# Expert tiles that add their gated rows to the output in DRAM, in place of a last phase that combines them

## The diff under test

Scattered rows grow from 256 to 272 columns: behind the 256 features stand the token's number and its eight gates. Rows of a tile are gathered in pairs, by one indirect DMA of 128 pairs. VectorE picks each row's gate for the tile's expert, keeps the token number, and multiplies the tile's result by the gate as it leaves PSUM. The main loop stores its sum to `out` itself, and two indirect DMAs a tile, with an accumulating add, add the 256 gated rows to their tokens' rows of `out`. The two scatters of a tile wait until both of the tile before have landed, since two tiles can hold the same token. Rows that fill up a tile point to 256 spare rows behind the output. `ydram`, `base` and the last phase are gone.

```diff
+ROW = D + 16
+NUMBER, GATES = D, D + 1
...
-            pool.wait_ge(scattered.sem, scattered.before(groups))
-            for i in range(tiles):
+            def load_rows(i):
                 if i >= 2:
                     pool.wait_ge(r_turned.sem, r_turned.at(i - 2, 0))
+                    pool.wait_ge(r_kept.sem, r_kept.at(i - 2, 0))
+                pool.indirect_dma_start(r_in[i % 2].rearrange("p h d -> p (h d)").bitcast(I32), None, pair_rows,
+                                        bass.IndirectOffsetOnAxis(ridx[:, i:i + 1], 0))\
+                    .then_inc(r_loaded[i % 2].by(0), 16)
+
+            def add_rows(i):
+                pool.wait_ge(r_out.sem, r_out.at(i, 0))
+                if i:
+                    pool.wait_ge(r_added[(i - 1) % 2].sem, r_added[(i - 1) % 2].at((i - 1) // 2, 1))
                 for h_ in range(2):
-                    pool.indirect_dma_start(r_in[i % 2][:, h_, :].bitcast(I32), None, slot_rows[:, :],
-                                            bass.IndirectOffsetOnAxis(ridx[:, h_, i:i + 1], 0))\
-                        .then_inc(r_loaded[i % 2].by(h_), 16)
-            pool.wait_ge(tables_made, 2)
-            for p_ in range(2):
-                pool.wait_ge(r_stored[p_].sem, r_stored[p_].before(tiles // 2))
-            for i in range(groups):
-                if i >= 2:
-                    pool.wait_ge(combined.sem, combined.at(i - 2, 0))
-                for c in range(2 * SEQS):
-                    n = i * 2 * SEQS + c
-                    pool.indirect_dma_start(c_y[i % 2][:, c, :], None, ydram[:, :],
-                                            bass.IndirectOffsetOnAxis(yidx[:, n:n + 1], 0))\
-                        .then_inc(y_loaded[i % 2].by(c), 16)
+                    pool.indirect_dma_start(out_rows, bass.IndirectOffsetOnAxis(r_number[:, 2 * i + h_:2 * i + h_ + 1], 0),
+                                            r_y[i % 2][:, h_, :], None, compute_op=ALU.add)\
+                        .then_inc(r_added[i % 2].by(h_), 16)
+            load_rows(0)
+            load_rows(1)
+            pool.wait_ge(base_stored.sem, base_stored.before(groups + 1))
+            pool.wait_ge(tail_rows, 16)
+            for i in range(2, tiles):
+                load_rows(i)
+                if i >= 4:
+                    add_rows(i - 4)
+            for i in range(tiles - 4, tiles):
+                add_rows(i)
...
+            def keep_numbers(i, ih, par):
+                dve.wait_ge(r_loaded[par].sem, r_loaded[par].at(ih, 0))
+                if par or i is not par:
+                    dve.wait_ge(r_kept.sem, r_kept.before(i))
+                dve.tensor_tensor(r_gates[:, :, :], r_in[par][:, :, GATES:GATES + E],
+                                  tile_is[:, bass.ds(i * E, E)].unsqueeze(1).to_broadcast([P, 2, E]), ALU.mult)\
+                    .then_inc(rows_step, 1)
+                dve.tensor_copy(r_number[:, bass.ds(i * 2, 2)], r_in[par][:, :, NUMBER].bitcast(I32))
+                dve.wait_ge(rows_step, i + 1)
+                dve.tensor_reduce(r_gate[:, bass.ds(i * 2, 2)], r_gates[:, :, :], AX, ALU.add)\
+                    .then_inc(r_kept.by(0), 1)
             def expert_out(i, ih, par):
                 dve.wait_ge(r_sums.sem, r_sums.at(i, 0))
+                dve.wait_ge(r_kept.sem, r_kept.at(i, 0))
                 if i is not par:
-                    dve.wait_ge(r_stored[par].sem, r_stored[par].before(ih))
-                dve.tensor_copy(r_y[par], ps[:, R_Y + par, :].rearrange("p (h d) -> p h d", h=2))\
-                    .then_inc(r_out.by(0), 1)
+                    dve.wait_ge(r_added[par].sem, r_added[par].before(ih))
+                for h_ in range(2):
+                    ins = dve.tensor_scalar(r_y[par][:, h_, :], ps[:, R_Y + par, h_ * D:(h_ + 1) * D],
+                                            r_gate[:, bass.ds(i * 2 + h_, 1)], None, ALU.mult)
+                ins.then_inc(r_out.by(0), 1)
...
-            for i in range(groups):
-                par, ih = i % 2, i // 2
-                dve.wait_ge(b_loaded[par].sem, b_loaded[par].at(ih, "base"))
-                dve.wait_ge(y_loaded[par].sem, y_loaded[par].at(ih, 2 * SEQS - 1))
...
-    out = nc.dram_tensor("out", v["x"].shape, F32, kind="ExternalOutput").ap()
+    out = nc.dram_tensor("out", (v["x"].shape[0] + 2, P, D), F32, kind="ExternalOutput").ap()
```

More of the change, by code:

```diff
@@ L105, in build @@
     assert seqs * P <= CAP - TILE and tiles % 2 == 0
-    base_rows = nc.dram_tensor("base", (groups, P, SEQS, D), F32, kind="Internal").ap()
-    slot_rows = nc.dram_tensor("slot_rows", (E * CAP + E * TILE, D), I32, kind="Internal").ap()
-    ydram = nc.dram_tensor("ydram", (tiles * TILE, D), F32, kind="Internal").ap()
+    slot_rows = nc.dram_tensor("slot_rows", (E * CAP + E * TILE, ROW), I32, kind="Internal").ap()
     experts_w = nc.dram_tensor("experts_w", (2, P, 2 * EXPERTS), F16, kind="Internal").ap()
@@ L164, in build @@
         xn = sb("xn", [P, SEQS, D], F32)
-        xd = sb("xd", [P, SEQS, D], F32)
+        xd = sb("xd", [P, SEQS, ROW], F32)
         XT = [sb(f"XT_{h}", [P, KT, TOK], F16) for h in "hl"]
@@ L187, in build @@
         sig = sb("sig", [P, SEQS, E], F32)
-        gates = sb("gates", [P, SEQS, E], F32)
         chosen = sb("chosen", [P, 2, SEQS, E], F32)
@@ L194, in build @@
         slot2 = sb("slot2", [P, 2, SEQS, E], F32)
-        gate2 = sb("gate2", [P, 2, SEQS, E], F32)
         slot_f = sb("slot_f", [P, 2 * SEQS], F32)
         slot_i = sb("slot_i", [P, 2 * SEQS], I32)
[L198 to L201, removed]
+        number = sb("number", [P, SEQS], F32)
+        number_i = sb("number_i", [P, SEQS], I32)
+        tile_is = hid[:, 0:tiles * E]
+        r_number = hid[:, 2048:2048 + 2 * tiles].bitcast(I32)
+        r_gate = hid[:, 3072:3072 + 2 * tiles]
+        r_gates = sb("r_gates", [P, 2, E], F32)
         tile_no = sb("tile_no", [P, tiles], F32)
@@ L204, in build @@
         row0 = sb("row0", [P, tiles], F32)
-        past = sb("past", [P, max(tiles, groups * 2 * SEQS)], F32)
+        past = sb("past", [P, tiles], F32)
         tile_e = sb("tile_e", [P, tiles], F32)
         expert = sb("expert", [P, tiles], I32)
-        ridx = sb("ridx", [P, 2, tiles], I32)
+        ridx = sb("ridx", [P, tiles], I32)
         pad_f = sb("pad_f", [P, 2, E], F32)
@@ L213, in build @@
         first_row = sb("first_row", [P, E], F32)
-        zeros = sb("zeros", [P, D], F32)
+        spare = sb("spare", [P, 2, ROW], F32)
         before16 = sb("before16", [P, P], F16)
@@ L295, in build @@
         tail_step = sem("tail_step")
+        rows_step = sem("rows_step")
         x_loaded = signal("x_loaded", ["x"], 16)
@@ L337, in build @@
         lg_tanh = signal("lg_tanh", range(1))
-        gates_ready = signal("gates_ready", range(1))
         tok_ready = signal("tok_ready", range(1))
@@ L354, in build @@
         dispatched = signal("dispatched", range(1))
-        combined_first = signal("combined_first", range(1))
         slots_ready = signal("slots_ready", range(1))
@@ L362, in build @@
         experts_loaded = sem("experts_loaded")
-        r_loaded = [signal(f"rows_loaded{p_}", range(2), 16) for p_ in range(2)]
+        r_loaded = [signal(f"rows_loaded{p_}", range(1), 16) for p_ in range(2)]
         r_turned = signal("rows_turned", range(1))
@@ L368, in build @@
         r_sums, r_out = signal("experts_sums", range(1)), signal("experts_out", range(1))
[L369 to L373, removed]
+        r_kept = signal("row_numbers_kept", range(1))
+        r_added = [signal(f"experts_added{p_}", range(2), 16) for p_ in range(2)]
+        tail_rows = sem("tail_rows")
         def w(part, name, t, lo_, n, m=P):
@@ L384, in build @@
         xg = a["x"].rearrange("(g s) t d -> g t s d", s=SEQS)
-        og = out.rearrange("(g s) t d -> g t s d", s=SEQS)
+        og = out[0:seqs, :, :].rearrange("(g s) t d -> g t s d", s=SEQS)
+        out_rows = out.rearrange("b t d -> (b t) d")
+        pair_rows = slot_rows.rearrange("(n h) d -> n (h d)", h=2)
         cg = a["ctx"].rearrange("(g s) t d -> g t s d", s=SEQS)
@@ L391, in build @@
         EW = QF
-        r_in = [xa[:, 2 * p_:2 * p_ + 2, :] for p_ in range(2)]
+        r_in = [KF[p_].bitcast(F32)[:, 0:2 * ROW].rearrange("p (h d) -> p h d", h=2) for p_ in range(2)]
         r_xt = [[XD[h_][:, :, p_ * TILE:(p_ + 1) * TILE] for h_ in range(2)] for p_ in range(2)]
@@ L397, in build @@
         R_T, R_H, R_Y = 0, 2, 4
-        yg = ydram.rearrange("(i h p) d -> i p h d", h=2, p=P)
-        c_base = [xa, xb]
-        c_y = [KF[p_].bitcast(F32).rearrange("p (n d) -> p n d", d=D) for p_ in range(2)]
         block = ctx.enter_context(nc.Block())
@@ L518, in run_turn @@
                     sp.wait_ge(summed.sem, summed.at(i - 1, 1))
-                    sp.dma_start(base_rows[i - 1], x_out[:, :, :]).then_inc(base_stored.sem, 16)
+                    sp.dma_start(og[i - 1], x_out[:, :, :]).then_inc(base_stored.sem, 16)
             sp.wait_ge(stacks_cleared, 3)
```

(104 more changed lines are left out.)

## The computation

```python
x = x + jnp.tanh(g_xattn[0]) * _L0_xattn_ref(_layernorm(x), ctx_1024, ctx_1024, mask_Bx1xSxS2_ik1)
x = x + jnp.tanh(g_ffn[0]) * _L0_ffn_ref(_layernorm(x), ...)       # top-1 of 8 small experts
x = x + jnp.tanh(g_xattn[1]) * _L1_xattn_ref(_layernorm(x), ctx_1024, mask_BxS2_ik0, ...)
x = x + jnp.tanh(g_ffn[1]) * _L1_ffn_ref(_layernorm(x), ...)

def _L1_ffn_ref(x, router_w, router_bias, sw1, sw3, sw2, ew1, ew2):
    xf = x.reshape(-1, C)
    shared_out = jax.nn.silu(xf @ sw1) * (xf @ sw3) @ sw2
    s = jax.nn.sigmoid(xf @ router_w.T)
    _, topk_idx = jax.lax.top_k(s + router_bias, TOP_K)            # 2 of 8
    s_sel = jnp.take_along_axis(s, topk_idx, axis=1)
    denom = s_sel.sum(axis=1, keepdims=True)
    gates = jnp.where(denom > 1e-09, s_sel / (denom + 1e-09), 1.0 / TOP_K)
    comb = jnp.einsum('nke,nk->ne', one_hot(topk_idx), gates)
    h = jax.nn.gelu(jnp.einsum('nd,edh->neh', xf, ew1), approximate=False)
    y = jnp.einsum('neh,ehd->ned', h, ew2)
    routed_out = jnp.einsum('ned,ne->nd', y, comb)
    return shared_out + routed_out
```

## The kernel as it stood

| | |
|---|---|
| median of three runs | 5084.85 us |
| profiled execution, its own time | 5077.78 us |
| span of the profile | 5076.0 us |
| PE (TensorE) busy | 3674.4 us (72%) |
| DVE (VectorE) busy | 2855.5 us (56%) |
| ACT (ScalarE) busy | 2247.3 us (44%) |
| POOL (GpSimd) busy | 3239.7 us (64%) |
| DMA | 395.13 MB, mean 78 GB/s |

### Its profile

How to read it: one execution, slowest core, us unless ns; L and a number is a source line. 1 busy time by engine, 2 the same in 40 slices (tenths; PEclk the granted TensorE clock), 3 DMA queues, 4 the chain that set the end, 5 groups by cost and what they waited for, 6 DMA issues and landing times. The chain is left out here.

```text
span 5076.0 us, 117155 instructions
## 1 busy us (share of the span) xinstructions
PE 3674.4 (72%) x40080; PEld 2738.1 (54%) x40081; DVE 2855.5 (56%) x7972; ACT 2247.3 (44%) x3903; POOL 3239.7 (64%) x3480
## 2 busy tenths in 40 slices
PE   0777777777777787787777878777777765999200
PEld 0555555555555555555555555555555544777200
DVE  2565556666665666566665656666665545555333
ACT  1454444444444454454444444444444433555100
POOL 3566666666666666666666666666666655555676
PEclk9898888888888888888888888888888987999655
DMA  3222222222222222222222222222222104444566
GB/s 128 54 60 59 59 58 58 59 57 60 59 59 58 58 60 60 59 58 58 58 58 58 58 58 59 61 59 59 60 58 56 31 26 159 147 147 148 176 200 194
DMA packets 281920, 395.13 MB, mean 78 GB/s; under 512 B 63527, under 2 KB 188221, under 8 KB 280381
## 3 DMA queue, kind: packets, MB, share of 16 engines
q1 hardware_dynamic: 243004, 283.16, 20.0%
q0 software_dynamic: 38400, 104.91, 6.8%
HBM read 157.15 MB, written 111.15 MB: 53 GB/s over the span
## 5 line engine op out<-in xcount | busy, mean ns | idle before, releaser
L624 POOL TENSOR_TENSOR prob<-prob 128x512 f16<-128x512 f32 x1024 | 1201.1, 1184 | 265.0 <-ACT prob L1145 263.1
L1395 DVE TENSOR_REDUCE negmax<-ps 128x4 bf16<-128x512 f32 x1024 | 703.1, 687 | 629.4 <-PE ps L780 597.4
L1143 ACT ACTIVATE prob<-ps,lnP 128x512 f32<-128x512 f32 x1024 | 700.5, 684 | 416.9 <-PE ps L807 416.1
L1145 ACT ACTIVATE prob<-ps,lnP 128x512 f16<-128x512 f32 x1024 | 704.4, 688 | 0.0
L780 PE MATMUL ps<-key_stack,query_stack 128*128 128x128 f16 x4096 | 437.4, 235 | 107.7 <-DMA query_stack<-Q_h 92.0
L825 PE MATMUL ps<-V_h,prob 128*128 128x17 f16 x8192 | 473.5, 173 | 28.8 <-DVE att L1383 17.9
L825 PEld LDWEIGHTS ps<-V_h,prob 128*128 128x128 f16 x8192 | 428.5, 98 | 97.0 <-issue 51.6
L804 PE MATMUL ps<-mT,pick 128*128 128x128 bf16 x4096 | 439.7, 235 | 34.9 <-DVE mT L1400 19.7
L807 PE MATMUL ps<-query_stack,key_stack 128*128 128x256 f16 x2048 | 433.7, 297 | 0.0
L632 POOL TENSOR_TENSOR x_after_c<-att,x_after_b 128x256 f32<-128x256 f32 x128 | 93.0, 727 | 510.4 <-DVE att L1383 510.4
L647 POOL TENSOR_TENSOR hid<-hid 128x256 f16<-128x256 f32 x256 | 172.7, 675 | 375.4 <-ACT hid L1174 371.9
(11 more groups left out here) (278 smaller groups left out, 10368.3 us busy)
## 6 DMA issues: line engine op xcount, KB each, us to landing
ydram<-x_ln SPq DMA_DIRECT2D x136, 256.0 KB
query_stack<-Q_h SPq DMA_DIRECT2D x1024, 32.0 KB, 2.0
x_ln<-in_x SPq DMA_DIRECT2D x32, 512.0 KB, 3.8
ctx_in<-in_ctx SPq DMA_DIRECT2D x32, 512.0 KB, 3.9
query_stack<-Q_l SPq DMA_DIRECT2D x512, 32.0 KB, 2.0
key_stack<-CT_h SPq DMA_DIRECT2D x256, 64.0 KB, 2.0
x_in<-in_x SPq DMA_DIRECT2D x32, 512.0 KB, 4.1
key_stack<-K_h SPq DMA_DIRECT2D x256, 64.0 KB
```

Source lines behind the costliest of these rows:

```text
L624: pool.tensor_tensor(PL[:, v % 4, :], P32[:, v % 4, :], PH[:, v % 4, :], ALU.subtract)\
L1143: act.activation(P32[:, v % 4, :], src, ACT.Exp, bias=lnP[:, :], scale=scale)\
L1145: act.activation(PH[:, v % 4, :], src, ACT.Exp, bias=lnP[:, :], scale=scale)\
L1395: dve.tensor_reduce(negmax[:, k % 2, 4 * r:4 * r + 4], ps[:, SQ, :].rearrange("p (c k) -> p c k", c=4), AX, ALU.max, negate=True).then_inc ...
```

## A guess before measuring

The prediction took the chain of scatters, not TensorE, to bound the expert stage at 4.85 us a tile: 4248 us without the old stages, plus 136 x 4.85 = 660 and about 17 us, makes 4925 us, between 4785 and 5095.

## On the chip

Slower: a run takes 1.2% more time than it did.

The changed kernel takes 5143.63 us (median of four runs, 5142.0 to 5143.87), beside 5084.99 us before (four runs as well, one more than in the table above). The ratio is 1.0115, with a 95% interval of 1.0097 to 1.0132.

A forecast was written before the change was run, and what follows sets the result against it.

The forecast's parts named there:

- the shape of the chain: Expert stage: each tile's scatters wait for the previous tile's landing; this chain, 4.85 us a tile, replaces TensorE as the limit.
- the removed work and the side work: Deleting the last phase saves about 340 us, all on the path; VectorE's extra small operations fit into the period.
- all three terms of the period: Expert stage, per tile: 1.25 us to the second issue, 3.4 us landing, 0.2 us release, together 4.85 us.
- the main loop: Before the expert stage: should stay as it is, despite rows of 1,088 instead of 1,024 bytes and fewer gate operations.
- the 17 us of filling and draining: Expert stage: about 17 us added to the 136 tile periods, taken from 4718.8 to 4736.2 us before.
- Issue: GpSimd in the expert stage: 1.25 us until a tile's second scatter is issued, taken from the gathers' spacing.
- Landing: Expert stage: an accumulating scatter lands an estimated 3.4 us after its issue, as it must read the row and write back.
- Release: Expert stage: about 0.2 us to release the wait after a tile's scatters have landed.
- The named way of losing: Expert stage: scatters landing later than 4.6 us after issue, for instance 6 us, giving period 7.45 us and 5280 us; slower 0.19.

## Looking back

### Why the prediction was wrong

The prediction said 4925 us, between 4785 and 5095, and gave "slower" a chance of 0.19.

**The main cause of the outcome.** The deleted phase was worth what it seemed, 340 us of span. The expert stage became 400 us longer, because its pace is no longer TensorE's 3.57 us a tile but a chain of adding scatters, 6.45 us a tile: the first scatter's issue, the second's landing (counted from the start of its issue) and the release of GpSimd, with nothing of one tile's chain overlapping the next. With the scatters left out, all else of the change in place, a tile took 3.7 us and the kernel 4756 us. With the scatters overwriting instead of adding it took 4896 us; with the add kept but odd tiles sent to a second tensor, so that a tile waits two tiles back, 4951 us.

**Right: the shape of the chain.** The forecast was that the wait for the previous tile's landing replaces TensorE as the limit, as a chain of the time to the second issue, its landing and the release. The trace shows exactly these links, 1.89 + 3.83 + 0.75 us. That the wait sets the pace was shown by taking it one tile further back, with a second tensor for the odd tiles: a tile took 5.05 us, GpSimd's bare issue time, and the kernel 4951 us, where the issues alone make 4952 us. The wait itself can't simply be dropped: two tiles may hold the same token. The Trainium skill, in "DMA: Bandwidth & Descriptors", section "Rules for kernel authors", states that an accumulate reads its destination and writes it later with nothing holding the bytes in between, and asks for a wait on the earlier DMA's semaphore. No run here shows a lost add.

**Right: the removed work and the side work.** The last phase's 340 us lay wholly on the path. VectorE's new operations, the wider rows and the pair gather add about 0.1 us a tile, 14 us in all.

**Wrong: all three terms of the period were too small**, 4.85 us forecast, 6.45 us measured. 136 x 1.6 us is 218 of the miss of 219 us; the main loop and the 17 us of filling and draining came out within a few us.

- *Issue, 1.25 us forecast, 1.88 us measured.* The gathers' 0.95 us was carried over to a scatter that adds. The add makes the issue 1.57 us; the same scatter without the add took 0.97 us. That is 0.63 us a tile in this term.
- *Landing, 3.4 us forecast as an estimate, 3.83 us measured.* A plain scatter landed 2.4 us after its issue, so the add costs 1.4 us, where 1.0 us had been allowed over the same 2.4 us. Since landing is counted from the start of the issue, 0.6 us of the 1.4 are the longer issue. Why the rest takes longer stays open. In a tile the two adding scatters made 289 packets, 256 of them of one row each, and took 2.5 us of the 16 engines; plain ones made 96 packets, with four rows in the larger ones, and took 0.6 us. The Trainium skill, in "Collectives: The Full Stack", section "The bandwidth ceiling", states for another case, a collective's ReduceScatter, that it is slow not for the addition but because the add needs two source reads. No run here shows the second read: the profile counts 109.05 MB read from HBM with the add and without it.
- *Release, about 0.2 us forecast without a row for it, 0.75 us measured* in the changed kernel, 0.77 us with plain scatters. This one could have been read ahead: in the kernel before, the last tile's store landed at 4735.40 us and GpSimd's first gather that waited for it started at 4736.22 us, 0.8 us later:

```profile
4733.31 2.09 DMA ydram<-x_ln
4735.40 0.03 issue
4735.43 0.04 POOLq L722
4735.47 0.75 issue
4736.22 0.94 POOL key_stack L728
```

**The named way of losing was the wrong one.** The prediction put "slower" at a landing later than 4.6 us. The landing stayed at 3.8 us and the kernel was slower all the same. By the prediction's own sum the change breaks even at a period of (5085 - 4248 - 17) / 136 = 6.03 us, where 4248 us is the main loop and 17 us the filling and draining. The issue (0.63 us over) and the release (0.55 us over) alone made up the 1.18 us that separated it from the forecast, before the landing's 0.4 us came on top. The range was too narrow because the text varied one link of a chain that stands 136 times in the sum.

### What to carry to other kernels

Before work is moved into a pipelined stage, write the new stage's longest serial chain with every link, the issue and the release among them, and multiply each link's doubt by the number of turns: here 0.2 us on each of three links is 82 us. A price taken from a plain transfer does not hold for one that adds, so leave it a wide range if no row shows it. When updates to shared rows must be ordered, the depth of that order matters as much as the price of one update: waiting one tile further back, with a second destination, was worth 193 us, before the cost of joining the two, which no run measured.

### What the runs showed of the hardware

The issue of an indirect DMA on GpSimd depends on what the transfer does: 1.57 us for 128 rows of 1,024 bytes that are added, 0.97 us for the same rows written. The adding transfer went out with one packet for each row, the plain one with packets of four rows (for 256 rows 256 packets against 64, apart from small ones). A wait of GpSimd on a DMA's landing took 0.75 us from the landing to the start of the next issue, while issues that waited for nothing followed each other after 0.30 us.

TensorE's granted clock fell to a mean of 0.91 of full speed in the changed kernel's expert stage, where the engine stood waiting for gathers for 222 of the 800 us from 4300 to 5100 us; before, it was 1.00 there, with the engine busy 372 of 400 us. So part of the time it lay at the lower of its two levels, 1.2 instead of 2.4 GHz, and the matmuls of 256 columns with an expert's first matrix took 315 ns in the mean instead of 275. From 4300 to 5100 us no matmul stands in the chain of waits, so this did not show in the time.
